# Two of three normalisation roots of the opening move behind the first expert splits on GpSimd, and the first expert's fetch moves ahead of other loads

## The chip, the cores and the metric

The kernel runs on one core of a Trainium2 chip. The metric is the device time of one execution in microseconds (us). TensorE (PE), VectorE (DVE), ScalarE (ACT), GpSimd (POOL) and SyncE (SP) each work through a queue of their own, in the order in which the program issues to it; semaphores tie them together. A wait holds everything that stands behind it in the same queue.

## What is computed

A gated cross-attention block and a gated mixture of experts, each behind a layer norm, for 8 sequences of 128 tokens with 256 channels:

```python
x = x + tanh(g_xattn) * xattn(layernorm(x), ctx, Wq, Wkv_expand, Wout)   # 16 heads, causal
x = x + tanh(g_ffn) * ffn(layernorm(x), Wr, Wg, Wu, Wd)

# ffn: 8 experts, the best 2 of each token
probs = softmax(x @ Wr); topk_w, topk_idx = top_k(probs, 2); topk_w /= sum(topk_w)
for i in range(8):
    w_i = sum(topk_w * (topk_idx == i))
    output += w_i * ((silu(x @ Wg[i]) * (x @ Wu[i])) @ Wd[i])
```

## The kernel before

The 1024 tokens are 8 blocks of 128 rows. The first norm is not applied to the rows: the queries come from the raw x, the mean is folded into Wq, and the reciprocal deviation enters as a scale when a score tile gets its mask.

**The opening.** SP and ScalarE issue the loads. VectorE takes the statistics of x in three parts (blocks 0 and 1; 2 and 3; 4 to 7; `PARTS`): bn_stats, bn_aggr, then a `tensor_scalar` that adds epsilon (L600 to L606, semaphore `eps1`). GpSimd makes the root of each part (`root_x`, L366: variance to the power -0.5, semaphore `rstd1`). VectorE's mask step `largest` (L648) of blocks 0, 2 and 4 waits for part 0, 1 and 2.

**Attention.** The loop runs over 32 head groups, four for each block. TensorE makes the scores (L907), VectorE masks and scales them and finds the largest (L648), ScalarE takes the exponential (L508), TensorE turns the result (L977), ScalarE or VectorE copies it out (L516, L704), TensorE multiplies with the values (L990). Later steps of a block are hung into the same loop with a lag in groups: turning the output back (L1031), dividing (L694), turning again (L1037), ScalarE's copy of that (L495), the output projection with `wo` (L1045), the residual (L657), the statistics for the second norm (L669, L671, semaphore `aggr2`), and 14 groups after a block's first group ScalarE's `norm_rows` (L479), which applies the second norm and needs GpSimd's `shift`.

**GpSimd during attention.** Besides the roots, GpSimd splits the weights of the 8 experts into a high and a low part for TensorE (`split_expert`): three pieces for each expert, one multiply by one (L378) and one subtraction (L381) each. Behind expert 1 come three copies for the later sort (L399 to L403), which wait for the routing projection (`xr_done`, TensorE L1015). Behind experts 2 to 7 comes `root(e - 2)`, which makes the root and the shift of the second norm for a block (L386 to L390); the roots of blocks 6 and 7 come last.

**Where the experts' weights land.** Experts 0 and 1 are fetched in the opening, into the place that the split weights of expert 7 take later (`early`). Experts 2 and 3 are fetched into `stage` when the routing projection has read x from it. From expert 4 on, SP waits until the expert three before has been split, fetches (L321, L323), and then stores the normed rows of block e - 4 (L329).

**Behind attention.** The router's sort gives each token a place in a tile of one expert; GpSimd gathers the rows, TensorE runs 23 tiles of gate, up and down products, GpSimd scatters the results, and the last sum is made from them. TensorE waits for all splits ahead of the tiles.

Of the kernel before, what the change touches and what calls it, by code (L numbers as in the profile page):

```python
# [15 lines left out]
P = 128  # L16
# [5 lines left out]
def build_gated_block(nc, x, xT, ctx2, Wqr, Wkv2, WoT, Wo, Wgu, Wd, consts, consts16, out):  # L22
# [9 lines left out]
    NTOK, D = x.shape  # L32
# [20 lines left out]
    PARTS = [range(0, 2), range(2, 4), range(4, 8)]  # L53
# [4 lines left out]
    with ExitStack() as stack:  # L58
# [23 lines left out]
        wo = sb("wo", [P, KC, R])  # L82
# [97 lines left out]
        def f(ap):  # L180
            return ap.bitcast(F32)
# [114 lines left out]
        @block.sync  # L296
        def _(sp):
            def load_rows(part):
                b = slice(PARTS[part].start, PARTS[part].stop)
                sp.dma_start(xs[:, b, 0:D], x_v[:, b, :]).then_inc(in_x[part], 16)  # L300

            def load_turned(half):
                tok = bass.ts(half, HALF)
                sp.dma_start(xTr[:, :, tok], xT_v[:, :, tok]).then_inc(in_xT[half], 16)

            sp.dma_start(wqr[:, 0, :], Wqr_v[:, 0, :]).then_inc(in_q, 16)
            load_turned(0)
            sp.dma_start(ctx, ctx2).then_inc(in_kv, 16)
            load_rows(0)

            sp.wait_ge(in_kv, 32)
            sp.wait_ge(in_xT[0], 16)
            sp.dma_start(cst[:, SMALL:], consts[:, SMALL:]).then_inc(in_ident, 16)
            load_turned(1)
            load_rows(1)
            load_rows(2)
            sp.dma_start(wo[:, :, 0:D], WoT.rearrange("(c p) n -> p c n", p=P)).then_inc(in_o, 16)

            def load_expert(e):
                raw, loaded = (early[e], in_early[e]) if e < 2 else (stage[:, e % 2, :], in_w[e % 2])  # L320
                sp.dma_start(raw[:, 0:KC * F2].rearrange("p (c n) -> p c n", c=KC),  # L321
                             Wgu[e].rearrange("(c p) n -> p c n", p=P)).then_inc(loaded, 16)
                sp.dma_start(raw[:, KC * F2:].rearrange("p (c n) -> p c n", c=KC),  # L323
                             Wd[e].rearrange("(c p) n -> p c n", p=P)).then_inc(loaded, 16)

            def store(b):

                sp.wait_ge(norm2, b + 1)
                sp.dma_start(xnd_v[:, b, :], nrm[:, b % 2, :]).then_inc(xn_stored[b % 2], 16)  # L329

            load_expert(0)
            load_expert(1)
            sp.dma_start(cst16[:, P:], consts16[:, P:]).then_inc(in_rest, 16)

            sp.wait_ge(xr_done, 1)
            load_expert(2)
            load_expert(3)
            for e in range(4, E):

                sp.wait_ge(w_split, PIECES * (e - 1))  # L340
                load_expert(e)
                store(e - 4)
            for b in range(NB - 4, NB):
                store(b)

            all_sent(sp)
            for t in range(0, NB, 2):
                reload(sp, t)
            for t in range(0, NB, 2):
                store_row(sp, t)  # L350
            sp.wait_ge(out_done, 16 * NB)

        @block.gpsimd
        def _(pool):
            nc.gpsimd.memset(mean_of[:, :], QSCALE / D).then_inc(mean_of_set, 1)
            nc.gpsimd.memset(mhalf[:, :, :], -0.5).then_inc(mhalf_set, 1)
            nc.gpsimd.memset(one[:, :], 1.0).then_inc(mhalf_set, 1)
            nc.gpsimd.memset(unused[:, 0:1], 0.0).then_inc(ys_free, SLOTS)
            nc.gpsimd.memset(v[:, :, :, HD:HD + 1], 1.0).then_inc(pads_set, 1)
            nc.gpsimd.memset(v[:, :, :, HD + 1:VW], 0.0).then_inc(pads_set, 1)  # L360
            pool.wait_ge(mhalf_set, 2)

            def root_x(part):
                pool.wait_ge(eps1, part + 1)
                t = slice(PARTS[part].start, PARTS[part].stop)
                nc.gpsimd.tensor_tensor(rstd_x[:, t, :], mv[:, t, 1:2], mhalf[:, t, :], ALU.pow).then_inc(rstd1, 1)  # L366
            for part in range(len(PARTS)):
                root_x(part)

            def split_expert(e):  # L370
                if e < 2:
                    pool.wait_ge(in_early[e], 32)
                else:
                    pool.wait_ge(in_w[e % 2], 32 * (e // 2))
                for n in range(PIECES):
                    part = slice(PIECE * n, PIECE * n + PIECE)
                    src = early[e][:, part] if e < 2 else stage[:, e % 2, part]
                    nc.gpsimd.tensor_tensor(W[:, e, 0, part], src, one[:, :].to_broadcast([P, PIECE]), ALU.mult  # L378
                                            ).then_inc(w_hi, 1)
                    pool.wait_ge(w_hi, PIECES * e + n + 1)  # L380
                    nc.gpsimd.tensor_tensor(W[:, e, 1, part], src, f(W[:, e, 0, part]), ALU.subtract).then_inc(w_split, 1)  # L381

            def root(b):

                pool.wait_ge(aggr2, b + 1)
                nc.gpsimd.tensor_tensor(mv[:, b, 1:2], mv[:, b, 1:2], eps, ALU.add).then_inc(eps2, 1)  # L386
                pool.wait_ge(eps2, b + 1)
                nc.gpsimd.tensor_tensor(rstd[:, b, :], mv[:, b, 1:2], mhalf[:, 0, :], ALU.pow).then_inc(rstd2_done, 1)
                pool.wait_ge(rstd2_done, b + 1)
                nc.gpsimd.tensor_scalar(shift[:, b, :], mv[:, b, 0:1], rstd[:, b, :], -1.0, ALU.mult, ALU.mult  # L390
                                        ).then_inc(shift_done, 1)

            for e in range(E):
                split_expert(e)
                if e == 1:

                    pool.wait_ge(in_rest, 16)
                    pool.wait_ge(xr_done, 1)
                    nc.gpsimd.tensor_tensor(places, col_no.unsqueeze(2).to_broadcast([P, P, TOPK * NB]),  # L399
                                            one[:, :].unsqueeze(2).to_broadcast([P, P, TOPK * NB]), ALU.mult).then_inc(places_set, 1)  # L400
                    nc.gpsimd.tensor_tensor(tiles, tile_no.unsqueeze(2).to_broadcast([P, J, TOPK * NB]),
                                            one[:, :].unsqueeze(2).to_broadcast([P, J, TOPK * NB]), ALU.mult).then_inc(places_set, 1)
                    nc.gpsimd.tensor_tensor(numbers, assignment, one[:, :].to_broadcast([P, TOPK * NB]), ALU.mult).then_inc(places_set, 1)  # L403
                if e >= 2:
                    root(e - 2)
            for b in range(E - 2, NB):
                root(b)

            pool.wait_ge(idx_set, 1)
            for u in range(2):  # L410
                pool.wait_ge(xn_stored[u], 16 * NB // 2)

            for j in range(1, NTILES + 1 + SEND_LAG):
                t = tile_due(j, FREE_LAG)
                if t is not None and t <= NTILES - SLOTS:
                    pool.wait_ge(y_sent[t % SLOTS], 16 * uses(t))
                    nc.gpsimd.memset(unused[:, t:1 + t], 0.0).then_inc(ys_free, 1)
                t = tile_due(j, 0)
                if t is not None:
                    if t > SLOTS:  # L420
                        pool.wait_ge(xgT_done, t - SLOTS)
                    nc.gpsimd.indirect_dma_start(xg[:, t % SLOTS, :], None, xnd,  # L422
                                                 bass.IndirectOffsetOnAxis(ap=idx[:, 0, t:t + 1], axis=0)
                                                 ).then_inc(xg_in[t % SLOTS], 16)
                t = tile_due(j, SEND_LAG)
                if t is not None:
                    if t == 1:
                        pool.wait_ge(idx_set, 2)
                    pool.wait_ge(y_out, t)
                    nc.gpsimd.indirect_dma_start(yout, bass.IndirectOffsetOnAxis(ap=idx[:, 1, t:t + 1], axis=0),  # L430
                                                 ys[:, t % SLOTS, :], None).then_inc(y_sent[t % SLOTS], 16)

            for i, t in enumerate(ON_POOL):
                pool.wait_ge(add0_done, t + 1)
                pool.wait_ge(weighted, i + 1)
                nc.gpsimd.tensor_tensor(xs[:, t, 0:D], xs[:, t, 0:D], ys[:, t, :], ALU.add).then_inc(last_done, 1)
# [789 lines left out]
```

## Time and profile before

| | |
|---|---|
| Median of 3 runs | 194.04 us (193.59 to 195.0) |
| The profiled execution: time, span from first to last instruction | 194.21 us, 192.4 us |
| Mean granted TensorE clock | 0.911 |
| TensorE busy | 158.3 us (82%) |
| GpSimd busy | 122.8 us (64%) |
| VectorE busy | 111.0 us (58%) |
| ScalarE busy | 96.3 us (50%) |

Busy time is the sum over an engine's instructions. An idle time in brackets is that of the engine just before an instruction, with the instruction that ended it behind the arrow. L12 is line 12 of the kernel before.

### The profile page before, as it was taken

To read this page: it belongs to the slowest core of one execution; us is meant where nothing else is said; L and a number is where in the kernel's file an instruction comes from. 1 tells how busy PE (TensorE), PEld (TensorE's weight loads), DVE (VectorE), ACT (ScalarE), POOL (GpSimd) and SP (SyncE) were. 2 spreads that over 40 slices of the span, in tenths; PEclk is the share of its full clock that TensorE was granted. 3 is DMA by queue.
4 is the path that set the end of the run, shared out by engine and by line. 5 is a ranking of instruction groups with operands and counts; after the bars stand their busy time and mean duration, and the time that the engine had idled before them with its cause. 6 is when DMAs were issued, how large, how long until landed. Compare 5 with 4: busy or idle time off the path is not lost.

```text
span 192.4 us, 3903 instructions
## 1 busy us (share of the span) xinstructions
PE 158.3 (82%) x1103; PEld 111.8 (58%) x1103; DVE 111.0 (58%) x477; ACT 96.3 (50%) x288; POOL 122.8 (64%) x154
## 2 busy tenths in 40 slices
PE   7399999999992999999795489999999999992000
PEld 7364666456561655565463328888888888882000
DVE  0129458889894288989868734444444444430191
ACT  3024782878645476787853414554455445551140
POOL 4001013999999999999992187477887777335071
PEclk9859999999999579999999669999999999999555
DMA  6899000360005042441001123233332243212792
GB/s 166 266 322 339 1 5 0 121 211 0 0 5 173 20 164 56 167 143 53 0 27 55 32 68 102 75 112 82 111 108 96 99 112 88 78 58 83 241 331 82
DMA packets 13348, 20.45 MB, mean 106 GB/s; under 512 B 1872, under 2 KB 8016, under 8 KB 13328
## 3 DMA queue, kind: packets, MB, share of 16 engines
q1 hardware_dynamic: 9120, 11.87, 19.0%
q0 software_dynamic: 2208, 6.03, 10.2%
q10 hardware_dynamic: 2000, 2.31, 3.4%
q8 instruction: 10, 0.16, 0.4%
q14 instruction: 10, 0.08, 0.2%
HBM read 15.09 MB, written 5.11 MB: 105 GB/s over the span
## 4 chain that ended last, share of the span: by engine, by line
PE 56%; POOL 15%; DVE 12%; DMA 9%; issue 3%; ACT 1%; ACTq 0%; SPq 0%; DVEq 0%; POOLq 0%
PE ps L1124 8%; PE ps L1125 8%; PE ps L1126 8%; POOL W L381 6%; PE ps L907 6%; POOL W L378 5%; PE ps L881 3%; DMA first_weights<-Wo 3%; PE ps L977 3%; DMA kb<-yout 3%; PE ps L1045 3%; PE ps L1157 3%; PE ps L1135 3%; DVE ps L648 2%; POOL first_weights L399 2%
## 5 line engine op out<-in xcount | busy, mean ns | idle before, releaser
L648 DVE CUSTOM_DVE_ANT_0 ps<-ps,cst,rstd_x 128x128 f32<-128x128 f32 x128 | 37.2, 354 | 9.7 <-PE ps L907 9.7
L508 ACT ACTIVATE prob<-ps,negm 128x128 f32<-128x128 f32 x128 | 37.0, 390 | 0.3 <-DVE negm L648 0.3
L430 POOL DMA_INDIRECT yout<-stage,idx x23 | 22.7, 986 | 13.4 <-ACT stage L574 8.4
L422 POOL DMA_INDIRECT qT<-xnd,idx x23 | 22.5, 978 | 9.0 <-DVE idx L806 4.0
L907 PE MATMUL ps<-kb,qT 32*128 32x256 f32 x128 | 23.3, 441 | 3.5 <-ACT prob L508 3.3
L381 POOL TENSOR_TENSOR W<-stage,W 128x512 fp32r<-128x512 f32 x18 | 22.9, 1271 | 1.4
L836 DVE TENSOR_TENSOR nrm<-ps,prob 128x256 f32<-128x256 f32 x23 | 9.8, 425 | 21.9 <-ACT prob L562 21.9
L977 PE MATMUL ps<-cst,prob 128*128 128x128 f32 x124 | 20.4, 289 | 0.0
L366 POOL TENSOR_TENSOR rstd_x<-mv,mhalf 128x2 f32<-128x2 f32 (+1 forms) x3 | 2.4, 814 | 27.9 <-DVE mv L606 27.9
L1124 PE MATMUL ps<-W,xgT 128*128 x46 | 20.1, 437 | 0.0
L562 ACT ACTIVATE prob<-ps 128x256 f32<-128x256 f32 x23 | 8.8, 383 | 22.5 <-PE ps L1126 22.5
L378 POOL TENSOR_TENSOR W<-stage,one 128x512 fp32r<-128x512 f32 x18 | 18.7, 1041 | 0.0
L977 PEld LDWEIGHTS ps<-cst,prob 128*128 128x128 f32 x124 | 14.6, 145 | 6.9 <-issue 5.2
L1125 PE MATMUL ps<-W,xgT 128*128 x46 | 18.2, 396 | 0.0
L1126 PE MATMUL ps<-W,xgT 128*128 x46 | 18.1, 394 | 0.0
L648 DVE DVE_READ_ACCUMULATOR2_ANT negm<- 128x1 f32 x128 | 18.1, 141 | 0.0
L516 ACT COPY pT<-ps 128x512 f32<-128x512 f32 x23 | 13.8, 598 | 8.6 <-PE ps L977 8.6
L828 DVE TENSOR_TENSOR xgT<-ps,xgT 128x256 fp32r<-128x256 f32 x23 | 9.8, 425 | 11.8 <-ACT xgT L555 11.8
L907 PEld LDWEIGHTS ps<-kb,qT 32*128 32x128 f32 x128 | 10.0, 191 | 11.0 <-issue 6.8
L1124 PE MATMUL ps<-W,rT 128*128 x46 | 14.9, 323 | 0.1
L990 PE MATMUL ps<-pT,v 128*32 128x128 f32 x240 | 13.2, 294 | 1.0 <-DVE oT L685 1.0
L1126 PE MATMUL ps<-W,rT 128*128 x46 | 13.0, 282 | 0.0
(151 smaller groups left out, 329.1 us busy)
## 6 DMA issues: line engine op xcount, KB each, us to landing
stage<-Wgu SPq DMA_DIRECT2D x6, 512.0 KB, 3.5
stage<-Wd SPq DMA_DIRECT2D x6, 256.0 KB, 3.9
stage<-xT SPq DMA_DIRECT2D x2, 512.0 KB, 5.0
W<-Wgu SPq DMA_DIRECT2D x2, 512.0 KB, 7.2
xnd<-nrm SPq DMA_DIRECT2D x8, 128.0 KB, 1.9
kb<-yout SPq DMA_DIRECT2D x4, 256.0 KB, 5.1
kb<-yout ACTq DMA_DIRECT2D x4, 256.0 KB, 5.6
xs<-x SPq DMA_DIRECT2D x2, 256.0 KB, 5.6
```

Of the source, the lines that this page charges most:

```text
L378: nc.gpsimd.tensor_tensor(W[:, e, 0, part], src, one[:, :].to_broadcast([P, PIECE]), ALU.mult).then_inc(w_hi, 1)
L381: nc.gpsimd.tensor_tensor(W[:, e, 1, part], src, f(W[:, e, 0, part]), ALU.subtract).then_inc(w_split, 1)
L422: nc.gpsimd.indirect_dma_start(xg[:, t % SLOTS, :], None, xnd, bass.IndirectOffsetOnAxis(ap=idx[:, 0, t:t + 1], axis=0)).then_inc(xg_in[t ...
L430: nc.gpsimd.indirect_dma_start(yout, bass.IndirectOffsetOnAxis(ap=idx[:, 1, t:t + 1], axis=0), ys[:, t % SLOTS, :], None).then_inc(y_sent[ ...
L508: op = nc.scalar.activation(prob[:, n % 2, j * P:(j + 1) * P], ps[:, n % 4, j * P:(j + 1) * P], ACT.Exp, bias=negm[:, n % 4, j:j + 1], sca ...
L516: nc.scalar.copy(pT[:, n % 2, :], ps[:, 4 + n % 2, :]).then_inc(pT_act, 1)
L648: op = nc.vector.tensor_tensor_reduce(head, head, mask, rstd_x[:, b, :], LARGEST, ALU.add, ALU.min, negm[:, n % 4, j:j + 1])
L907: mm = nc.tensor.matmul(ps[:, (first + i) % 4, 2 * P * part:2 * P * part + 2 * P].rearrange("p (h k) -> p h k", h=2), qT[rows, c, bass.ts( ...
L977: mm = nc.tensor.transpose(ps[:, 4 + n % 2, j * P:(j + 1) * P], prob[:, n % 2, j * P:(j + 1) * P], identf)
L1124: nc.tensor.matmul(out_, a_hi, b_hi, start=first, stop=False)
L1125: nc.tensor.matmul(out_, a_hi, b_lo, start=False, stop=False)
L1126: return nc.tensor.matmul(out_, a_lo, b_hi, start=False, stop=last)
```

## The change

GpSimd's order was: three roots, expert 0, expert 1, the sort's copies, expert 2, and so on. It becomes: root 0, expert 0, root 1, expert 1, root 2, the sort's copies, expert 2, and so on. In SP's queue, the two transfers of expert 0 are issued ahead of the load of blocks 4 to 7 of x and of the load of `wo`. No instruction is added or removed.

```diff
@@ block.sync
             load_turned(1)
             load_rows(1)
-            load_rows(2)
-            sp.dma_start(wo[:, :, 0:D], WoT.rearrange("(c p) n -> p c n", p=P)).then_inc(in_o, 16)
...
             load_expert(0)
+            load_rows(2)
+            sp.dma_start(wo[:, :, 0:D], WoT.rearrange("(c p) n -> p c n", p=P)).then_inc(in_o, 16)
             load_expert(1)
             sp.dma_start(cst16[:, P:], consts16[:, P:]).then_inc(in_rest, 16)
@@ block.gpsimd
-            for part in range(len(PARTS)):
-                root_x(part)
-
...
+            root_x(0)
             for e in range(E):
                 split_expert(e)
+                if e == 0:
+                    root_x(1)
                 if e == 1:
+                    root_x(2)
 
                     pool.wait_ge(in_rest, 16)
                     pool.wait_ge(xr_done, 1)
```

## Rows read from the trace of the kernel before

**Rows 1.** Page, chain that ended last: share of the span by engine.

```profile
PE 56%; POOL 15%; DVE 12%; DMA 9%; issue 3%; ACT 1%; ACTq 0%; SPq 0%; DVEq 0%; POOLq 0%
```

**Rows 2.** Timeline of GpSimd: start us, us, engine line op out<-in xcount [idle before].

```profile
15.98 0.73 POOL L366 TENSOR_TENSOR rstd_x<-mv,mhalf 128x2 f32<-128x2 f32 x1 [13.10 <-DVE mv L606]
25.84 0.71 POOL L366 TENSOR_TENSOR rstd_x<-mv,mhalf 128x2 f32<-128x2 f32 x1 [9.13 <-DVE mv L606]
32.19 1.01 POOL L366 TENSOR_TENSOR rstd_x<-mv,mhalf 128x4 f32<-128x4 f32 x1 [5.64 <-DVE mv L606]
33.17 1.03 POOL L378 TENSOR_TENSOR W<-W,one 128x512 fp32r<-128x512 f32 x1
34.28 1.28 POOL L381 TENSOR_TENSOR W<-W 128x512 fp32r<-128x512 f32 x1
...
47.25 3.60 POOL L399 TENSOR_TENSOR first_weights<-cst,one 128x2048 f16<-128x2048 bf16 x1
...
51.77 1.04 POOL L378 TENSOR_TENSOR W<-stage,one 128x512 fp32r<-128x512 f32 x1
...
59.97 1.04 POOL L378 TENSOR_TENSOR W<-stage,one 128x512 fp32r<-128x512 f32 x1
```

**Rows 3.** Timeline of ScalarE, same columns.

```profile
50.12 0.37 ACT L495 COPY attT<-ps 128x256 f32<-128x256 f32 x1 [1.64 <-PE ps L1037]
...
55.42 0.58 ACT L516 COPY pT<-ps 128x512 f32<-128x512 f32 x1
60.04 0.60 ACT L479 ACTIVATE nrm<-xs,shift,rstd 128x256 f32<-128x256 f32 x1 [4.03 <-POOL shift L390]
...
61.54 0.38 ACT L495 COPY attT<-ps 128x256 f32<-128x256 f32 x1
...
73.18 0.37 ACT L495 COPY attT<-ps 128x256 f32<-128x256 f32 x1 [0.84 <-PE ps L1037]
...
81.76 0.37 ACT L495 COPY attT<-ps 128x256 f32<-128x256 f32 x1 [1.16 <-PE ps L1037]
...
100.94 0.60 ACT L479 ACTIVATE nrm<-xs,shift,rstd 128x256 f32<-128x256 f32 x1 [1.67 <-POOL shift L390]
```

**Rows 4.** Timeline of TensorE, then stretches: us, busy PE, PEld, DVE, ACT, POOL, PEclk, DMA, GB/s.

```profile
61.72 0.70 PE L907 MATMUL ps<-kb,qT 32*128 32x256 f32 x4 [3.04 <-ACT prob L508]
...
56.00:61.50 5.50, 2.19 (x28) 1.32 (x26) 3.85 (x23) 1.47 (x6) 5.16 (x8) 1.00 0.29 88
61.50:73.10 11.60, 11.23 (x76) 6.56 (x76) 6.43 (x34) 6.84 (x22) 11.11 (x13) 0.71 0.36 119
73.10:81.70 8.60, 8.13 (x77) 4.93 (x76) 7.64 (x43) 6.62 (x21) 8.19 (x10) 1.00 0.33 110
```

**Rows 5.** Timeline of SP's queue, then each issue's KB and us to landing.

```profile
10.33 0.56 SPq L323 DMA_DIRECT2D W<-Wd  x1
...
12.21 0.49 SPq L333 DMA_DIRECT2D cst<-consts  x1
...
35.90 0.47 SPq L323 DMA_DIRECT2D stage<-Wd  x1
...
W<-Wd SPq DMA_DIRECT2D x1, 256.0 KB, 7.2
...
cst<-consts SPq DMA_DIRECT2D x1, 130.0 KB, 7.7
...
stage<-Wd SPq DMA_DIRECT2D x1, 256.0 KB, 4.1
```

**Rows 6.** Timeline of VectorE; last, the mask step's group: ns min/median/max, first and last start.

```profile
31.94 0.17 DVE L606 TENSOR_SCALAR mv<-mv 128x4 f32<-128x4 f32 x1
...
39.22 0.36 DVE L648 CUSTOM_DVE_ANT_0 ps<-ps,cst,rstd_x 128x128 f32<-128x128 f32 x1 [0.18 <-PE ps L907]
...
47.38 0.18 DVE L671 BATCH_NORM_AGGREGATE mv<-stat 128x2 f32<-128x6 f32 x1
...
L648 DVE CUSTOM_DVE_ANT_0 ps<-ps,cst,rstd_x x128: 340/355/360, 17.6 to 94.9; 128x128 f32<-128x128 f32 x128
```

## The prediction

> **What bounds the kernel now.** The place to start is the page's chain of work that ended last [rows 1]. TensorE holds 56% of it, as one expects of an attention and a mixture of experts, but GpSimd holds 15%, VectorE only 12% and ScalarE 1%. So a stretch of the span waits for GpSimd, and the question is which.
>
> GpSimd's timeline answers it [rows 2]. It has three short roots to make (0.7, 0.7 and 1.0 us), and each waits for VectorE's statistics: they run at 15.98, 25.84 and 32.19, with idle time of 13.10, 9.13 and 5.64 us ahead of them. Only then does the splitting of expert weights begin, at 33.17. Experts 0 and 1 take until 47.25, which is 14.08 us for two, or 7.04 us for one (three pieces, two instructions each). The three copies for the sort take until 51.77 (4.52 us). From 32.19 on no row has idle time ahead of it: one instruction stands behind the other. Expert 2 and block 0's root together take until 59.97, 8.20 us, so a root with its two small neighbours is 8.20 - 7.04 = 1.16 us.
>
> Who waits for that is seen on ScalarE [rows 3]. Its copy of a score tile ends at 55.42 + 0.58 = 56.00; the next instruction in its queue is the second norm of block 0, which needs GpSimd's shift, and it starts only at 60.04, after 4.03 us of idle time. Behind it in the same queue stand the exponentials of the next head group. TensorE needs these: its score matmul at 61.72 waited 3.04 us for ScalarE [rows 4].
>
> The stretches show a second bill [rows 4]. From 56.0 to 61.5 TensorE is busy 2.19 of 5.50 us. In the next stretch, 61.5 to 73.1, it is busy 11.23 of 11.60, but the granted clock is 0.71; this stretch mixes the two levels, 1.2 and 2.4 GHz. From 73.1 to 81.7 the clock is 1.00 again. So the wait is paid for once as a stop and once more as slow matmuls after it.
>
> How much both cost together is read from one instruction that comes once a block, ScalarE's copy of the turned attention output [rows 3]. Undisturbed blocks are 8.58 us apart (73.18 to 81.76, with the second norm already in the queue). From block 1's copy at 50.12, block 2's was due at 58.70 and block 3's at 67.28. They came at 61.54 and 73.18: late by 2.84 and then by 5.90 us. The 2.84 fits the wait: 4.03 less the 1.16 us that ScalarE idles anyhow ahead of this copy [rows 3]. The other 3.06 us came in the stretch of the low clock. Later blocks keep the 8.58, so 5.90 us is what GpSimd's lateness costs.
>
> **The change, part by part.** No instruction is added or removed; all steps are moves.
>
> *GpSimd's first expert, from behind the third root to behind the first.* Root 0 ends at 15.98 + 0.73 = 16.71. Expert 0's second transfer landed at 10.33 + 7.2 = 17.53 in the old order [rows 5], so its split starts between 16.71 and 17.53 and ends between 23.75 and 24.57. Root 1 could not run before 25.84 anyway [rows 2]: it comes at its old time and ends at 26.55. The move costs it nothing, since the split lies in what was 9.13 us of waiting; the cover left is over 1.2 us, and past that VectorE would not need root 1 until the mask step of block 2, at 39.22 [rows 6].
>
> *Expert 1 behind root 1.* It runs from 26.55 to 33.59. Its fetch is among the opening transfers, the last of which landed at 12.21 + 7.7 = 19.91 [rows 5].
>
> *The third root, now behind expert 1.* It was free to run at 32.19 and now runs 33.59 to 34.60, 1.4 us late. Block 4's mask step waits for it, two blocks behind 39.22, so near 56.4. It costs nothing.
>
> *The SP queue.* Expert 0's two transfers are issued ahead of the last four blocks' rows (512 KB) and of Wo's transposed copy (256 KB). The same bytes are issued in the same burst, so I take all of them to have landed by 19.91 [rows 5]; the rows are read just before 31.94 [rows 6], Wo behind 41 us, in block 0's output projection. The order costs nothing. It also brings little: at most the 0.82 us between 16.71 and 17.53, which stand ahead of a root that has to wait anyway.
>
> *What then follows on GpSimd.* The three sort copies wait for the routing projection, which SP also waits for before it issues expert 2: by 35.90 it is done [rows 5]. Copies: no later than 35.90 + 4.52 = 40.42. Expert 2 landed at 35.90 + 4.1 = 40.00. Its split: 40.42 to 47.46 instead of 51.77 to 58.8, 11.3 us earlier. Block 0's root now has to wait for VectorE's statistics, which end at 47.38 + 0.18 = 47.56 [rows 6], and its shift is ready at 47.56 + 1.16 = 48.72. ScalarE asks for it at 56.00. The wait of 4.03 us becomes a slack of 7.3 us.
>
> *Does the slack last?* From here GpSimd needs 7.04 + 1.16 = 8.20 us per block and attention gives it 8.58, so it becomes the one that waits, for the statistics, and each shift is ready some 7 us before it is asked for. SP's queue changes its binding wait too: expert 5's fetch stands behind the store of block 0's norm, which leaves ScalarE at 56.6, so it lands about 61; the split of expert 5 is due behind block 2's root at 47.56 + 2 x 8.58 + 1.16 = 65.9. Cover 5 us.
>
> *What is late next.* Nothing on GpSimd. Blocks 2 and 3 should run like those behind 73.1, with TensorE busy 8.13 of 8.60 us [rows 4]: TensorE and the hand-overs around it bound the attention. At its end ScalarE waited 1.67 us more for a shift, at 100.94 [rows 3], but the chain there runs through TensorE and VectorE, so I book no gain for it.
>
> *Prices not shown before.* The splits of experts 0 and 1 now lie beside VectorE work that had GpSimd idle beside it. The nearest row is the mask step: 128 of them took 340 to 360 ns, from 17.6 to 94.9 us [rows 6], beside an idle GpSimd early and a splitting one later. I take zero for it. One small VectorE instruction has no row beside a split: adding epsilon at 31.94 (0.17 us). Its bounds are 0 and one whole split instruction, 1.28 us [rows 2]; I take 0, by the mask step. A gain is excluded, since it waits for nothing there.
>
> The Trainium skill ("SBUF — State Buffer", section "Who interferes with whom") says that VectorE and GpSimd share a port pair as an exclusive lock, and that a VectorE instruction in a 2-port mode, which `tensor_scalar` can enter, or one with two SBUF inputs beside a reading GpSimd instruction, blocks fully until the other has finished. The mask step has only one tensor in SBUF, so its rows don't contradict the rule; epsilon is a `tensor_scalar` with its data in SBUF and could be hit once.
>
> **Sum.** 194.21 (the profiled execution: a span of 192.4 and 1.8 around it) - 2.84 - 3.06 = 188.31. Against the median of 194.04, which is 0.17 below the profiled run, it is 188.1. I say 188.3.
>
> **Rivals.**
> - *VectorE blocked at epsilon.* The third statistics meet expert 1's split; up to 1.28 us is lost once, at 31.94, where the masks of the next group follow in VectorE's queue. Time up to 189.6. For it: the pairing is new and has no row. Against: the mask rows. 1 in 10, inside the range.
> - *The clock stays low.* The stop goes, but the low clock comes anyway: 188.3 + 3.06 = 191.4. Against: it fell right behind the stop and is 1.00 in the block after [rows 4]. 1 in 20.
> - *No change.* The wait of ScalarE is hidden, or another takes its place at once. For it: TensorE holds most of the chain [rows 1] and is 8.13 of 8.60 us busy in a steady block. Against: TensorE itself stood 3.04 us for it. About 194.2, 1 in 20. [...]
> - *Slower.* GpSimd's new wait for expert 0 stands ahead of root 1. Were expert 0 late, root 1 would follow 7.04 + 0.71 us behind its landing, and the mask step at 39.22 would stall, with all masks queued behind it. It decides from a landing at 31.5; from 31.5 + 5.9 = 37.4 the gain is eaten (earlier, if the clock falls too), and a landing at 40 gives 188.3 + 8.5 = 196.8. Against: in the old order, which is the later one, it landed at 17.53. 1 in 50.
>
> **How the numbers follow.** Forecast with its own bounds: 17 in 20, of which the epsilon rival holds 2. Low clock 1, no change 1, the rest (slower, and mishaps I can't name) 1 in 20. The range goes from 187.2 to 190.4: below, the sum on the median (188.1), less the 0.45 by which the lowest run shown is under it and some 0.4 for the shift wait at the end that I booked at nothing; above, 188.3 + 1.28 + the 0.8 by which the highest run is over the profiled one. A measurement of this kernel tells about 1% from no change. Under 192.1: 0.9; within 1%: 0.06; over 196.0: 0.04.
>
> **What would show it.** GpSimd: first split near 17, root 1 still near 25.8, third root near 33.6, expert 2's split near 40. ScalarE: no idle time for the shift in the block loop. TensorE: granted clock 1.00 from 56 to 73, and the copies of the turned output at 58.7 and 67.3. The step is wrong if ScalarE still waits for a shift, if the period of blocks 2 and 3 is over 8.6 us, or if root 1 comes after 26.6.

## The result

The changed kernel takes 188.56 us (median of four runs, 187.24 to 189.28) against 193.81 before: a ratio of 0.9714 with a 95% interval of 0.9639 to 0.979. The forecast was 188.3, with a range of 187.2 to 190.4. Some executions of one and the same kernel run at a lower granted clock and take longer (204.69 us at most in the runs that follow); ratios and their intervals leave these out, medians and ranges include them if nothing else is said.

The page's chain that ended last, share of the span by engine, for the changed kernel. GpSimd, 15% of it before [rows 1], is down to 1%:

```profile
PE 63%; DVE 18%; DMA 10%; issue 4%; POOL 1%; ACT 1%; ACTq 0%; SPq 0%; DVEq 0%
```

GpSimd's timeline of the changed kernel (start us, us, engine line op out<-in xcount [idle before]); before: [rows 2]. Lines have moved: L375 and L378 are the two split instructions.

```profile
16.53 0.73 POOL L366 TENSOR_TENSOR rstd_x<-mv,mhalf 128x2 f32<-128x2 f32 x1 [13.65 <-DVE mv L607]
17.24 1.03 POOL L375 TENSOR_TENSOR W<-W,one 128x512 fp32r<-128x512 f32 x1
...
27.14 0.70 POOL L366 TENSOR_TENSOR rstd_x<-mv,mhalf 128x2 f32<-128x2 f32 x1 [2.83 <-DVE mv L607]
...
34.85 1.00 POOL L366 TENSOR_TENSOR rstd_x<-mv,mhalf 128x4 f32<-128x4 f32 x1
36.90 3.60 POOL L400 TENSOR_TENSOR first_weights<-cst,one 128x2048 f16<-128x2048 bf16 x1 [1.05 <-PE ps L1016]
...
41.41 1.04 POOL L375 TENSOR_TENSOR W<-stage,one 128x512 fp32r<-128x512 f32 x1
...
49.86 0.27 POOL L387 TENSOR_SCALAR shift<-mv,rstd 128x1 f32<-128x1 f32 x1
```

The split of expert 0 fills the wait ahead of root 1, expert 2's split begins at 41.41 instead of 51.77, and block 0's shift is ready at 49.86 + 0.27 = 50.13. ScalarE's timeline of the same run shows who had waited; before: [rows 3].

```profile
51.42 0.37 ACT L496 COPY attT<-ps 128x256 f32<-128x256 f32 x1 [1.65 <-PE ps L1038]
...
57.20 0.60 ACT L480 ACTIVATE nrm<-xs,shift,rstd 128x256 f32<-128x256 f32 x1
...
60.01 0.37 ACT L496 COPY attT<-ps 128x256 f32<-128x256 f32 x1 [1.17 <-PE ps L1038]
...
68.59 0.37 ACT L496 COPY attT<-ps 128x256 f32<-128x256 f32 x1 [1.17 <-PE ps L1038]
```

The second norm of block 0 starts at 57.20 with no idle time ahead of it, 7.07 us after its shift was ready. Blocks 1, 2 and 3 are 8.59 and 8.58 us apart; before, these steps were 11.42 and 11.64. And the two stretches in which the stop and the low clock lay (columns: us, busy PE, PEld, DVE, ACT, POOL, PEclk, DMA, GB/s; before: [rows 4]) now have TensorE busy at the full 2.4 GHz:

```profile
56.00:61.50 5.50, 5.01 (x48) 3.10 (x46) 5.11 (x29) 4.33 (x15) 4.89 (x7) 1.00 0.35 117
61.50:73.10 11.60, 11.12 (x106) 6.69 (x102) 10.07 (x56) 8.84 (x29) 10.66 (x13) 1.00 0.33 106
```

One thing did not fit: everything came 1.30 us later than forecast (51.42 against 50.12 for block 1's copy), and this execution took 189.28, with a span of 187.5 instead of 192.4 - 5.90 = 186.5. The first experiment looks at that.

### The profile page after: what moved, and what is told of

Same layout as the page of the kernel before. It is cut to its first block, busy times and chain, and to the rows that moved or that the text cites. A ratio compares the mean times of both kernels' runs of the same rounds, so it can differ in the third digit from the quotient of the medians.

```text
span 187.5 us, 3903 instructions
## 1 busy us (share of the span) xinstructions
PE 156.1 (83%) x1103; PEld 110.0 (59%) x1103; DVE 111.0 (59%) x477; ACT 96.2 (51%) x288; POOL 122.9 (66%) x154
## 4 chain that ended last, share of the span: by engine, by line
PE 63%; DVE 18%; DMA 10%; issue 4%; POOL 1%; ACT 1%; ACTq 0%; SPq 0%; DVEq 0%
PE ps L1125 9%; PE ps L1126 8%; PE ps L1127 8%; PE ps L908 8%; DVE ps L649 5%; PE ps L882 5%; DMA first_weights<-Wo 4%; PE ps L1046 4%; PE ps L978 4%; DMA kb<-yout 3%; PE ps L1158 3%; PE ps L1136 3%; PE ps L991 2%; PE ps L877 2%; DVE negm L649 2%
## 5 line engine op out<-in xcount | busy, mean ns | idle before, releaser
L378 POOL TENSOR_TENSOR W<-stage,W 128x512 fp32r<-128x512 f32 x18 | 22.8, 1269 | 1.4
L908 PE MATMUL ps<-kb,qT 32*128 32x256 f32 x128 | 22.4, 426 | 0.4 <-ACT prob L509 0.3
L978 PE MATMUL ps<-cst,prob 128*128 128x128 f32 x124 | 19.5, 279 | 0.0
L375 POOL TENSOR_TENSOR W<-stage,one 128x512 fp32r<-128x512 f32 x18 | 18.7, 1039 | 0.0
L978 PEld LDWEIGHTS ps<-cst,prob 128*128 128x128 f32 x124 | 14.0, 140 | 6.6 <-issue 4.8
```

Source lines behind the costliest of these rows:

```text
L908: mm = nc.tensor.matmul(ps[:, (first + i) % 4, 2 * P * part:2 * P * part + 2 * P].rearrange("p (h k) -> p h k", h=2), qT[rows, c, bass.ts( ...
L978: mm = nc.tensor.transpose(ps[:, 4 + n % 2, j * P:(j + 1) * P], prob[:, n % 2, j * P:(j + 1) * P], identf)
```

## The experiments

The theory (A): only the lateness of GpSimd's shift against ScalarE's request counts, and it is paid for twice, as a stop of TensorE and as a stretch of low clock. The rivals: part of the gain is SP's new order; the gain follows the time that GpSimd wins; the second 3 us are not the clock's.

### The changed kernel again

> The changed kernel once more, to part what the change does from what the opening does. In its first profile every block came 1.30 us later than forecast, and the lateness was there before GpSimd's first split began. Theory A (the opening's transfers and TensorE's clock there scatter from run to run, whatever the order behind them): 187.2 to 189.3, block 1's copy of the turned output between 50.1 and 51.5 in this profile, and the time from that copy to the end of the span 136 us as in the first profile, 6 less than before. Theory B (the new order delays the opening by 1.3 us): block 1's copy at 51.4 again, time near 188.6.

188.38 us (six runs, 186.22 to 190.02; ratio 0.9699, 0.9628 to 0.977). TensorE's timeline in the opening, where it waits for Wo, in the changed kernel's first profile:

```profile
9.38 1.29 PE L934 MATMUL ps<-first_weights 128*128 128x8 f32 x8 [3.29 <-DMA first_weights<-Wo]
```

In this one, with ScalarE's copy of block 1:

```profile
8.25 1.03 PE L934 MATMUL ps<-first_weights 128*128 128x8 f32 x8 [2.07 <-DMA first_weights<-Wo]
...
48.67 0.37 ACT L496 COPY attT<-ps 128x256 f32<-128x256 f32 x1 [1.65 <-PE ps L1038]
```

The stretch from 14 to 16 us (granted clock third from the end), in the first profile and in this one:

```profile
14.00:16.00 2.00, 2.00 (x6) 1.17 (x7) 2.00 (x6) 1.32 (x3) 0.00 (x0) 0.50 1.06 384
```

```profile
14.00:16.00 2.00, 1.93 (x13) 0.68 (x9) 1.97 (x6) 1.26 (x2) 1.15 (x2) 1.00 1.09 381
```

With the same program, block 1's copy came at 48.67, 2.75 us earlier than in the first profile and outside the 50.1 to 51.5 that I had set. Wo landed 1.1 us earlier, and the granted clock was at 1.00 from 14 us on where it had been 0.50. Wo's landing lies ahead of the first transfer that the change moves (issued at 9.79 and 8.64 us), and the program is the same, so the opening scatters by itself, by more than I had allowed. Nor is a delay by the new order seen: with expert 0's split ahead of root 1 this copy came between 48.67 and 51.42 us in the seven profiles where expert 0 is fetched in the opening, and with the old order between 48.49 and 50.12 in four. From block 1's copy to the end of the span it is 187.5 - 51.42 = 136.1 and 185.1 - 48.67 = 136.4 us; before it was 192.4 - 50.12 = 142.3. Measured from there the change brings 5.9 to 6.2 us, and the forecast term was 5.90.

### GpSimd's order alone

```diff
@@ block.sync
             load_rows(1)
+            load_rows(2)
+            sp.dma_start(wo[:, :, 0:D], ...).then_inc(in_o, 16)
...
             load_expert(0)
-            load_rows(2)
-            sp.dma_start(wo[:, :, 0:D], ...).then_inc(in_o, 16)
```

(against the changed kernel)

> GpSimd's new order with SP's old one. Theory A (the fetch order is worth nothing, since the transfers land before 20 us and the split stands ahead of a root that waits anyway): as the changed kernel, 188.0 to 188.8; first split at 17.5 to 18.5, root 1 still at 25.8 to 27.2 behind VectorE's statistics. Rival B (the fetch order matters, because expert 0 comes too late without it): root 1 late, time above 189.5.

189.17 us (187.21 to 190.58; ratio 0.9732, 0.9649 to 0.9814), 0.4 us over the range that I had set and 0.3 under the rival's. Over the executions that the ratio uses the median is 188.52, and 188.35 for the repeated changed kernel. GpSimd's timeline:

```profile
17.58 1.04 POOL L375 TENSOR_TENSOR W<-W,one 128x512 fp32r<-128x512 f32 x1 [2.45 <-DMA W<-Wd]
...
24.77 0.70 POOL L366 TENSOR_TENSOR rstd_x<-mv,mhalf 128x2 f32<-128x2 f32 x1
```

Without SP's new order GpSimd stands 2.45 us for expert 0, and root 1 comes right behind the split instead of after a pause. The difference between the medians lies within the scatter of either, so a worth of SP's order is not shown. In the trace root 1 runs at 24.77, ahead of the 25.8 to 27.2 that I had set because the opening was quick, against 24.38 in the repeated changed kernel with nearly the same opening, and no mask step waits for it in either.

### SP's order alone

```diff
@@ block.sync
-            load_rows(2)
-            sp.dma_start(wo[:, :, 0:D], ...).then_inc(in_o, 16)
...
             load_expert(0)
+            load_rows(2)
+            sp.dma_start(wo[:, :, 0:D], ...).then_inc(in_o, 16)
```

(against the kernel before)

> SP's new order with GpSimd's old one. Theory A: as the kernel before, 193.5 to 194.3, with ScalarE's wait of 4.0 us for block 0's shift and the low clock behind it. Rival B (part of the gain is SP's): at or under 192.

193.43 us (ratio 0.9974, 0.9935 to 1.0013): as before, and 0.1 us under the range that I had set. ScalarE's timeline has the old wait in full:

```profile
58.38 0.60 ACT L479 ACTIVATE nrm<-xs,shift,rstd 128x256 f32<-128x256 f32 x1 [4.00 <-POOL shift L390]
```

### Half of the move

```diff
@@ block.gpsimd, against the changed kernel
                 if e == 0:
                     root_x(1)
-                if e == 1:
                     root_x(2)
+                if e == 1:
```

> Half of the move: root 0, expert 0, root 1, root 2, expert 1. Expert 1 then runs from 33.2 to 40.2, the sort's copies to 44.8, expert 2 to 51.8, block 0's shift is ready at 53.0, and ScalarE asks at 56.0. Theory A (only lateness against ScalarE's request counts): slack 3 us, no wait, the whole gain stays: 188.0 to 188.8. Rival B (the gain goes with the time that GpSimd starts earlier): GpSimd has won 7 of the 11 us, so some two thirds of the gain, about 190.3.

188.82 us (ratio 0.977, 0.9712 to 0.9828). Expert 2's split begins at 43.36, against 38.99 in the repeated changed kernel with an opening of nearly the same length, and ScalarE's norm still has no idle time ahead of it. GpSimd's row of the repeated changed kernel, then GpSimd's and ScalarE's rows of this run:

```profile
38.99 1.04 POOL L375 TENSOR_TENSOR W<-stage,one 128x512 fp32r<-128x512 f32 x1 [0.29 <-DMA stage<-Wd]
```

```profile
43.36 1.04 POOL L375 TENSOR_TENSOR W<-stage,one 128x512 fp32r<-128x512 f32 x1
...
54.55 0.60 ACT L480 ACTIVATE nrm<-xs,shift,rstd 128x256 f32<-128x256 f32 x1
```

The whole gain with 4.4 us less of head start: the gain does not follow GpSimd's time. The interval alone would still admit the rival's 190.3; the trace does not, since the copies of blocks 1, 2 and 3 (48.77, 57.36 and 65.94) stay 8.59 and 8.58 us apart.

### Dead work on GpSimd: six, ten and twelve multiplies

```diff
@@ split_expert, against the changed kernel
                     src = early[e][:, part] if e < 2 else stage[:, e % 2, part]
+                    for k in range(6 if (e, n) == (1, 0) else 0):   # or 10, or 12
+                        nc.gpsimd.tensor_tensor(W[:, e, 0, part], src, one[:, :].to_broadcast([P, PIECE]), ALU.mult
+                                                ).then_inc(dose, 1)
+                        pool.wait_ge(dose, k + 1)
```

> The changed kernel with six dead multiplies on GpSimd ahead of expert 1 instead of ten: 6.7 us. Theory A (a slack of 7.1 us): block 0's shift is ready just ahead of ScalarE's request, no wait above 0.5 us, no stop, no low clock: 188.0 to 189.0. Rival B (GpSimd's time counts in proportion): 6.7 of 11.2 us, some 3.3 us lost: 191.5 to 192.

> The changed kernel with ten more multiplies of 1.04 us on GpSimd ahead of expert 1's first piece (its high part written ten times more), each waited for: 11 to 11.5 us of dead work, about what the change gave GpSimd. Everything else keeps the new order. Theory A (only the lateness of block 0's shift counts): the slack of 7.1 us turns into a wait of 4 us, the stop and the low clock come back: 193.5 to 194.5. Rival B (the gain came from splits lying beside the opening, or from the order of roots and transfers): 188 to 190.

> The same with twelve: 13.4 us. Theory A: ScalarE's wait for block 0's shift is 4.5 to 5.5 us (the run with ten showed 2.5), the stop behind it 1.16 less, and a stretch of low clock follows: 195 to 197. Rival B (by proportion): 194.5 to 195.

ScalarE's timelines, with six, with ten, and with twelve:

```profile
55.90 0.60 ACT L485 ACTIVATE nrm<-xs,shift,rstd 128x256 f32<-128x256 f32 x1
...
94.98 0.60 ACT L485 ACTIVATE nrm<-xs,shift,rstd 128x256 f32<-128x256 f32 x1 [1.62 <-POOL shift L392]
```

```profile
50.03 0.37 ACT L501 COPY attT<-ps 128x256 f32<-128x256 f32 x1 [1.64 <-PE ps L1043]
...
58.42 0.60 ACT L485 ACTIVATE nrm<-xs,shift,rstd 128x256 f32<-128x256 f32 x1 [2.51 <-POOL shift L392]
59.93 0.38 ACT L501 COPY attT<-ps 128x256 f32<-128x256 f32 x1
...
73.86 0.37 ACT L501 COPY attT<-ps 128x256 f32<-128x256 f32 x1 [2.73 <-PE ps L1043]
```

```profile
49.87 0.37 ACT L501 COPY attT<-ps 128x256 f32<-128x256 f32 x1 [1.64 <-PE ps L1043]
...
60.47 0.60 ACT L485 ACTIVATE nrm<-xs,shift,rstd 128x256 f32<-128x256 f32 x1 [4.71 <-POOL shift L392]
...
61.98 0.38 ACT L501 COPY attT<-ps 128x256 f32<-128x256 f32 x1
...
73.62 0.37 ACT L501 COPY attT<-ps 128x256 f32<-128x256 f32 x1 [0.84 <-PE ps L1043]
```

| dead multiplies | ScalarE's wait, us | time, us | ratio (interval) |
|---|---|---|---|
| 0 | none | 188.38 | 0.9699 (0.9628 to 0.977) |
| 6 (6.6 us) | none | 188.41 | 0.9759 (0.9669 to 0.9849) |
| 10 (11.1 us) | 2.51 | 193.79 | 0.9965 (0.9906 to 1.0025) |
| 12 (13.4 us) | 4.71 | 194.74 | 1.0031 (0.9991 to 1.0071) |

Six and a half microseconds of dead work cost nothing: the shift still comes ahead of the request. With ten and twelve the wait is back, and the time is that of the kernel before within the scatter.

With ten I had expected a wait of 4 us and there were 2.51. In the changed kernel GpSimd stood idle for 1.05 us ahead of the sort's copies and for 0.45 us ahead of block 0's root; the dead work fills both first, and 11.11 - 1.05 - 0.45 - 7.07 = 2.54. This trace is of an execution of 200.17 us (the eight that the ratio uses have a median of 193.16), so nothing behind the wait is compared with the kernel before.

With twelve, block 2 came 12.11 us behind block 1 and block 3 11.64 behind block 2: a stop of 3.53 and a second bill of 3.06 us. The second bill is the one of the kernel before to the hundredth, although the stop is 0.7 us longer. The time came out 0.3 us under the range that I had set and inside the rival's 194.5 to 195, so here the time does not part the two; the run with six and ScalarE's wait do. The third root, which the dead work delays too, is no cause: in none of the three traces does a mask step wait for it.

### The filled stop

```diff
@@ block.tensor, against the kernel before, behind the turn of block b's attention output
                     mm.then_inc(attT_done, 1)
+                    if b == 2:
+                        pe.wait_ge(in_rest, 16)
+                        for _ in range(26):
+                            nc.tensor.matmul(ps[:, 6, 2 * P:4 * P], identb, cst16[:, 0:2 * P], start=True, stop=True)
```

> The kernel before, with 26 matmuls of 128x256 bf16 (about 0.107 us each, 2.8 us in all) on TensorE where it stands for ScalarE's exponential behind block 2's second turn; their product is thrown away. The stop stays, but TensorE is not idle in it. Theory A (two bills: 2.84 us for the stop, 3.06 for the low clock behind it): block 2's copy of the turned output still about 11.4 us behind block 1's, block 3's now 8.6 behind block 2's, granted clock 1.00 from 61.5 to 73, time 190.6 to 191.4. Rival B (the second 3 us belong to something else than the clock): 193.5 to 194.5, or slower by the fillers.

193.26 us (ratio 0.9973, 0.9925 to 1.0021): no gain, against theory A. But the trace bears out the clock. Two stretches behind the stop, columns as above:

```profile
61.50:65.00 3.50, 3.33 (x27) 2.12 (x27) 1.23 (x8) 3.05 (x11) 3.42 (x4) 1.00 0.37 131
65.00:69.00 4.00, 4.00 (x43) 2.44 (x41) 3.86 (x22) 2.98 (x9) 3.75 (x6) 1.00 0.22 63
```

The timelines of TensorE and, below, of ScalarE:

```profile
58.50 3.00 PE L1042 MATMUL ps<-cst 128*128 128x256 bf16 x26
61.67 0.70 PE L907 MATMUL ps<-kb,qT 32*128 32x256 f32 x4 [0.17 <-ACT prob L508]
...
61.50 0.38 ACT L495 COPY attT<-ps 128x256 f32<-128x256 f32 x1
...
70.36 0.37 ACT L495 COPY attT<-ps 128x256 f32<-128x256 f32 x1 [0.55 <-PE ps L1037]
...
100.90 0.60 ACT L479 ACTIVATE nrm<-xs,shift,rstd 128x256 f32<-128x256 f32 x1 [4.45 <-POOL shift L390]
```

With TensorE kept busy the clock stays at 1.00, and block 3's copy comes at 70.36 instead of 73.18: 2.8 of the 3.06 us are won there. They are lost again at 100.90. GpSimd makes block 5's shift at the same 100.9 as in the kernel before [rows 3], since eight splits in a row from 33.2 end no sooner, and ScalarE, now earlier, waits 4.45 instead of 1.67 us for it, with the last copies of the attention queued behind. The time that GpSimd loses in the opening is thus paid for at a third place, which stood hidden behind the first two.

### The filled stop, and block 5's root ahead of the last split

```diff
@@ block.gpsimd, against the kernel with the filled stop
             for e in range(E):
+                if e == E - 1:
+                    root(e - 2)
                 split_expert(e)
...
-                if e >= 2:
+                if 2 <= e < E - 1:
                     root(e - 2)
```

> The kernel before with the filled stop, and with block 5's root ahead of expert 7's split on GpSimd instead of behind it. In the run with the filled stop alone, block 3's copy came 2.8 us earlier, but at the end of attention ScalarE stood 4.45 us for block 5's shift, which GpSimd made at 100.9 as in the kernel before, since eight splits in a row end no earlier. Theory C (that wait gave back the 2.8 us): block 5's shift ready near 95, no wait of ScalarE for it, time 190.6 to 191.4. Rival B (the clock's 3 us were never to be had at the end): 193 to 194, as with the filled stop alone.

191.64 us (ratio 0.9885, 0.9818 to 0.9952), beside 193.95 for the kernel before. ScalarE's norm of block 5 no longer waits:

```profile
94.98 0.60 ACT L481 ACTIVATE nrm<-xs,shift,rstd 128x256 f32<-128x256 f32 x1
```

So the wait at the end had given the clock's 2.8 us back. By the medians some 2.3 of them now reach the end (0.9 to 3.5 by the interval), 0.2 us less than I had set. Part of the rest is seen in GpSimd's and VectorE's timelines: the last split now lies beside the sort, and a step of it that took 0.29 us takes 0.66. The kernel before, then this one:

```profile
104.16 0.29 DVE L760 TENSOR_TENSOR v<-top_e,cst 128x128 f32<-128x128 uint32 x1
```

```profile
99.22 1.26 POOL L381 TENSOR_TENSOR W<-stage,W 128x512 fp32r<-128x512 f32 x1
...
99.97 0.66 DVE L762 TENSOR_TENSOR v<-top_e,cst 128x128 f32<-128x128 uint32 x1
```

Measured from block 1's copy, the profiled execution is 2.8 us ahead of the kernel before at the end of attention, 2.1 at the first expert tile, and 0.8 at the end of the span. What is lost last lies between the second and the third expert tile: 3.3 us at a granted clock of 0.55, where the kernel before took 1.8 at 1.00. The profile of GpSimd's order alone has the same place with 3.1 us at 0.55, so it occurs without the filled stop and the moved root too.

The moved root without the filled stop was not run. But with six dead multiplies ScalarE waited 1.62 us for the same shift, and from block 1's copy to the end of the span it was 186.2 - 50.12 = 136.1 us, as in the changed kernel without that wait; so there that wait alone cost nothing.

### Expert 0 late

```diff
@@ block.sync, against the changed kernel
-            load_expert(0)
             load_rows(2)
...
             sp.wait_ge(xr_done, 1)
+            load_expert(0)
             load_expert(2)
```

> The changed GpSimd order, but expert 0 is fetched only behind the routing projection, with experts 2 and 3: it lands near 40 us. This is the slower case of the forecast, priced there with a landing at 40 at 196.8. Theory A (root 1 stands behind the wait for expert 0, so VectorE's masks stall): root 1 near 47 to 48, a stall of the masks of 7 to 8 us, and a stretch of low clock behind it; 196 to 200. Rival B (the stall is small, since GpSimd catches up): within 1 us of the changed kernel.

201.56 us over the two executions that the ratio uses (203.11 over all four; ratio 1.0393, 1.0218 to 1.0567): slower than before, slower than the price of 196.8, and above the 200 up to which I had expected it. The trace is of an execution of 203.81 us. GpSimd's, VectorE's and ScalarE's timelines:

```profile
40.60 1.05 POOL L375 TENSOR_TENSOR W<-W,one 128x512 fp32r<-128x512 f32 x1 [23.84 <-DMA W<-Wd]
...
47.63 0.71 POOL L366 TENSOR_TENSOR rstd_x<-mv,mhalf 128x2 f32<-128x2 f32 x1
...
48.51 0.36 DVE L649 CUSTOM_DVE_ANT_0 ps<-ps,cst,rstd_x 128x128 f32<-128x128 f32 x1 [9.38 <-POOL rstd_x L366]
...
51.09 0.37 ACT L496 COPY attT<-ps 128x256 f32<-128x256 f32 x1 [10.73 <-PE ps L1038]
...
63.05 0.37 ACT L496 COPY attT<-ps 128x256 f32<-128x256 f32 x1 [1.33 <-PE ps L1038]
...
110.07 0.60 ACT L480 ACTIVATE nrm<-xs,shift,rstd 128x256 f32<-128x256 f32 x1 [3.76 <-POOL shift L387]
```

The mechanism is the one named: root 1 stands behind the wait for expert 0, and the mask step behind root 1, for 9.38 us. The price lacked two terms. The next block takes 63.05 - 51.09 = 11.96 us instead of 8.58, with a granted clock of 0.50 from 48 to 54 us and 0.57 from 54 to 60, and at 110.07 ScalarE waits 3.76 us for GpSimd's late stream, the third place of the run with the filled stop.

## Why the prediction was right

**The moves on GpSimd** went as worked out. Expert 0's split came at 17.24 (forecast 16.71 to 17.53). Once the 1.30 us of this opening are taken off, root 1 is at its old place and the third root at 34.85 - 1.30 = 33.55 (33.59). The shift was ready 7.07 us ahead of the request (7.3). As read, root 1 at 27.14 met the sign of being wrong that I had set (after 26.6); that sign left no room for a late opening, and in the repeat root 1 came at 24.38. SP's order is worth nothing that can be measured, as costed; the run with it alone shows that.

**The sum.** Stop and low clock are gone, and from block 1's copy on the span is shorter by 5.9 to 6.2 us, against 5.90; the medians differ by 5.25 us here and by 6.09 in the repeat. The median came out 0.26 us above the forecast, less than the opening scatters.

**Where the working fell short.** The step "late by 2.84 and then by 5.90 us, so 5.90 is what GpSimd's lateness costs" holds for this change. But I read it as two bills that add up, and the second is worth nothing by itself: with the clock kept up and GpSimd as late as ever the time stayed, because the end of GpSimd's stream at 100.9 held ScalarE. What the stop alone is worth was not run. Nor is 3.06 us a fixed price for a stop: it came behind stops of 2.84 and 3.53 us, but in the long execution with ten dead multiplies a stop of 1.32 us was followed by 8.56 us lost; whether the stop alone did that is open.

I booked the wait at 100.94 at nothing. That holds while it is this short, as the run with six dead multiplies shows; it fails where the blocks ahead come earlier and GpSimd's stream does not. The slower rival (196.8 for a landing at 40 us, 201.56 when run) named the low clock in a parenthesis without a price and left that wait out.

**The epsilon rival** was right as to the mechanism and wrong as to its price. VectorE's and GpSimd's timelines of the changed kernel, then of the run with GpSimd's order alone:

```profile
33.24 0.33 DVE L607 TENSOR_SCALAR mv<-mv 128x4 f32<-128x4 f32 x1
...
32.50 1.04 POOL L375 TENSOR_TENSOR W<-W,one 128x512 fp32r<-128x512 f32 x1
```

```profile
30.38 0.82 DVE L607 TENSOR_SCALAR mv<-mv 128x4 f32<-128x4 f32 x1
...
30.13 1.04 POOL L375 TENSOR_TENSOR W<-W,one 128x512 fp32r<-128x512 f32 x1
```

The step took 0.17 us before [rows 6]. Now it takes 0.33 and 0.82, and ends at 33.57 and 31.20, each time within 0.03 us of the end of the split instruction that it meets (33.54 and 31.17). With half of the move, where no split runs then, it takes 0.17 again. I had taken zero, by the mask step, which does not show the effect. This is as the Trainium skill has it ("SBUF — State Buffer", section "Who interferes with whom"): a `tensor_scalar` in SBUF can need the port pair that GpSimd holds, and then waits until GpSimd's instruction has ended. It cost next to nothing in the end. In the first profile VectorE's step at 30.92 stood 1.29 us behind the one of before, and block 1's copy 1.30: what epsilon lost was made up in the slack of the queues behind it.

## What to carry to other kernels

An engine that is not the bottleneck is worth work where another engine's queue stops for what it makes; the gain is read from a step that returns every block, and it ends as soon as the product comes ahead of the request, however much earlier. Ask before costing one bill alone whether the same late stream has a second place where it will be waited for. A wait for a transfer ahead of a short instruction that others need makes the transfer's landing part of their path.

## What was not expected of the hardware

- A stop of the attention of 2.84 and one of 3.53 us were each followed by 3.06 us lost in a stretch at a mean granted clock of 0.71. In an execution of 200.17 us a stop of 1.32 us was followed by 8.56 us lost, at a granted clock of 0.50 from 61.5 to 81.0 us. With 26 matmuls that nobody needs in the stop, the clock stayed at 1.00 and 2.8 of these us were not lost in that stretch.
- VectorE instructions that met a GpSimd elementwise instruction took longer: adding epsilon 0.33 and 0.82 instead of 0.17 us, ending with it, and a comparison with two SBUF inputs 0.66 instead of 0.29 us, ending 0.15 us behind the split that it met. The mask step, with one of its tensors in PSUM, took 354 ns before and 353 after on average.
- The opening of one and the same program scattered by 2.75 us between two profiles, with differences in the landing of the first transfers and in the moment at which the clock rose.
